# Scatters by source on GpSimd: the staged loop against a straight program with eight under way

### What is the reference?

```python
edge_index = jnp.stack([src, dst])
x = _layernorm(x + _L0_gnn_ref(x, edge_index, edge_attr_4, ...))   # attention, batch norm
x = _layernorm(x + _L1_gnn_ref(x, edge_index, edge_weight, ...))   # two graph convolutions
x = _layernorm(x + _L2_gnn_ref(x, edge_index, edge_weight, ...))   # mean of neighbours
x = _layernorm(x + _L3_gnn_ref(x, edge_index, edge_weight, ...))   # sums by the other endpoint

def _L3_gnn_ref(input, edge_index, edge_vals, weight, bias):
    support = jnp.matmul(input, weight)
    dst, src = (edge_index[0], edge_index[1])
    messages = support[src] * edge_vals[:, None]
    output = jax.ops.segment_sum(messages, dst, num_segments=input.shape[0])
    return output + bias
```

### Which lines change?

Before, the scatters went in groups of four. For each group GpSimd copied four columns of slots and four of records into one of two small buffers, waited for its own copies, and issued four scatters from the buffer; a group waited until the group two before it had landed. The groups ran in a loop. Now the program is straight, each scatter takes its slots and records where they lie in the large tiles, and each waits only for the one eight before it.

```diff
-    row, rec = s.sb("sc_row", [P, 2, SC_EACH], I32), s.sb("sc_rec", [P, 2, SC_EACH, REC_SRC])
-    landed = [s.sem(f"sc_landed{h}") for h in range(2)]
-    staged, issued = s.sem("sc_staged"), s.sem("sc_issued")
+    AHEAD = 8
+    landed = [s.sem(f"sc_landed{h}") for h in range(AHEAD)]
 
     def program(pool):
-        def group(g, h, again):
-            at = g * SC_EACH + (first + h) * SC_EACH
-            if again:
-
-                pool.wait_ge(landed[h], g * (SC_EACH * 8))
-            pool.tensor_copy(row[:, h, :], col(slots, at, SC_EACH))
-            pool.tensor_copy(rec[:, h, :, :], col(records, at, SC_EACH)).then_inc(staged, 1)
-            pool.wait_ge(staged, g + (h + 1))
-            pool.sem_inc(issued, 1)
-            for n in range(SC_EACH):
-                pool.indirect_dma_start(table, bass.IndirectOffsetOnAxis(row[:, h, n:n + 1], 0),
-                                        rec[:, h, n, :], None).then_inc(landed[h], 16)
-
-        assert groups % 2 == 0
-        for h in range(2):
-            group(0, h, False)
-        if groups > 2:
-            with pool.Fori(1, groups // 2) as i:
-                for h in range(2):
-                    group(i * 2, h, True)
-        for h in range(2):
-            pool.wait_ge(landed[h], groups // 2 * SC_EACH * 16)
+        count = groups * SC_EACH
+        for n in range(count):
+            j = first * SC_EACH + n
+            if n >= AHEAD:
+
+                pool.wait_ge(landed[n % AHEAD], n // AHEAD * 16)
+            pool.indirect_dma_start(table, bass.IndirectOffsetOnAxis(slots[:, j:j + 1], 0),
+                                    records[:, j, :], None).then_inc(landed[n % AHEAD], 16)
+        for h in range(AHEAD):
+            pool.wait_ge(landed[h], (count - h + AHEAD - 1) // AHEAD * 16)
     return program
```

### Where does the old version spend its time?

The page is one execution under the profiler, slowest core; times in us unless marked ns, Lnnn a source line. Parts: engine busy times, 40 slices in busy tenths (PEclk is TensorE's granted clock), DMA queues, the critical chain, the costliest instruction groups (busy, mean ns, idle before and its releaser), DMA issues. The chain is left out here.

```text
span 4429.1 us, 53980 instructions
## 1 busy us (share of the span) xinstructions
PE 3039.4 (69%) x11557; PEld 1586.6 (36%) x11558; DVE 1761.4 (40%) x4352; ACT 919.2 (21%) x2408; POOL 2849.0 (64%) x3191
## 2 busy tenths in 40 slices
PE   7677764477777565655567777776888887577774
PEld 6444442244444243333332222332333333232221
DVE  8466564666666661222221222263222234122223
ACT  3111111466666550000020000031000013000002
POOL 5677776666666676666656666666666667566663
PEclk8778777799999886677788999997999999799997
DMA  3211111366565062333326666643666651366664
GB/s 105 77 62 51 65 47 41 131 170 168 164 170 165 23 157 86 92 92 91 92 82 210 180 184 180 182 108 98 182 183 183 184 146 58 112 184 183 183 181 152
DMA packets 220017, 576.10 MB, mean 130 GB/s; under 512 B 63334, under 2 KB 67438, under 8 KB 219436
## 3 DMA queue, kind: packets, MB, share of 16 engines
q0 software_dynamic: 170144, 465.11, 37.3%
q1 hardware_dynamic: 49714, 109.17, 7.7%
HBM read 527.32 MB, written 46.77 MB: 130 GB/s over the span
## 5 line engine op out<-in xcount | busy, mean ns | idle before, releaser
L1673 PE MATMUL g_part<-g_rows,g_hot 128*128 x3328 | 1562.3, 615 | 622.0 <-issue 308.0
L1673 PEld LDWEIGHTS g_part<-g_rows,g_hot 128*128 128x128 f32 x3328 | 680.1, 218 | 1503.3 <-issue 1471.4
L1638 DVE TENSOR_SCALAR g_hot<-k_columns,k_rec 128x128 f32<-128x128 f32 x1248 | 352.7, 363 | 893.4 <-PE g_part L1673 535.7
L1232 POOL DMA_INDIRECT at_rows<-h_table,at_index x392 | 387.8, 989 | 240.9 <-ACTq L1258 131.1
L1294 PE MATMUL at_part<-at_rows,at_hot 128*128 x832 | 395.1, 559 | 181.7 <-DVE at_hot_first L1308 67.5
L1593 POOL DMA_INDIRECT g_rows<-hidden_scaled_w,k_rec x392 | 371.7, 948 | 207.0 <-issue 98.2
L1593 POOL DMA_INDIRECT g_rows<-support,rs_rec_src x392 | 371.6, 948 | 207.1 <-SPq L1581 97.1
L1593 POOL DMA_INDIRECT g_rows<-x_w_neigh,k_rec x392 | 372.6, 951 | 205.0 <-issue 96.2
L1593 POOL DMA_INDIRECT g_rows<-x_scaled_w,k_rec x392 | 372.5, 950 | 199.9 <-issue 109.8
L1622 ACT COPY k_acc<-g_part 128x512 f32<-128x512 f32 (+1 forms) x100 | 53.2, 532 | 2151.7 <-PE g_part L1673 1410.5
L675 POOL DMA_INDIRECT edges_by_dst<-fr_records,f_dst_slots x392 | 385.5, 984 | 167.6 <-issue 166.8
(11 more groups left out here) (419 smaller groups left out, 3533.5 us busy)
## 6 DMA issues: line engine op xcount, KB each, us to landing
f_rows<-low_rows SPq DMA_DIRECT2D x28, 896.0 KB
f_x_in<-in_x SPq DMA_DIRECT2D x25, 256.0 KB, 2.7
h_table<-f_h SPq DMA_DIRECT2D x25, 256.0 KB
gat_h_all<-h_table SPq DMA_DIRECT2D x5, 1280.0 KB
n_x<-in_x SPq DMA_DIRECT2D x25, 256.0 KB
x<-n_out SPq DMA_DIRECT2D x25, 256.0 KB
hidden_scaled_w<-k_acc SPq DMA_DIRECT2D x25, 256.0 KB
n_x<-x SPq DMA_DIRECT2D x25, 256.0 KB
```

Source lines behind the costliest of these rows:

```text
L1232: pool.indirect_dma_start(rows[:, n, 0:F], None, h_table, bass.IndirectOffsetOnAxis(index[:, h, n:n + 1], 0)).then_inc(gathered[n], 16)
L1638: dve.tensor_scalar(hot[:, j % RING, :], k.columns[:, 0:P], rec[:, j, R_LOCAL:R_LOCAL + 1], rec[:, j, R_W:R_W + 1], ALU.is_equal, ALU.mult ...
L1673: pe.matmul(part[:, bass.ds(tile[n] % BANKS, 1), 0:width].rearrange("p o f -> p (o f)"), hot[:, u % RING, :], rows[:, bass.ds(place[n], 1) ...
```

### What were the times without the change?

| what | value |
|---|---|
| time, median of 3 | 4431.98 us |
| profiled execution | 4431.33 us, span 4429.1 us |
| GpSimd (POOL) busy | 2849.0 us, 64% |
| TensorE (PE) busy | 3039.4 us, 69% |
| scatters L214, in passes n1 to n4 | 312, mean 1021 ns |
| scatters L214, in bn and in mx | 48, mean 1092 ns; 32, mean 1458 ns |
| copies L209 and L210, in n1 to n4 | 78 and 78, mean 259 and 232 ns |
| gathers L1593 of one aggregate, a straight program | 392, mean 948 ns |
| scatters L291 in front, a straight program | 25, mean 1361 ns |

### Faster or slower?

The kernel now needs 4.6% more time.

The changed kernel took 4637.38 us (median of 8, 4628.46 to 4643.88) beside 4431.42 us for the kernel before (median of 8). The ratio is 1.0464 (95% interval 1.045 to 1.0479): 206 us slower. The forecast was 4366 us, with a range of 4348 to 4386 us, and faster.

The account below looks back on a forecast made before the run. GpSimd's scatter pace was taken to bound five blocks, up to the tails where it works alone; savings of 7, 11, 11, 16 and 21 us in bn to n4 made 66 us, so 4432 - 66 = 4366 us, range 4348 to 4386 us.

Parts of the forecast that it names:

- GpSimd's own saving: In the scatter shares: four scatters take about 5.1 us without copies and their wait, not 5.92, saving 0.82 us a group.
- five blocks in which GpSimd ends last: bn, n1, n2, n3 and n4: only scatters run at their ends, so GpSimd's pace bounds the time there.
- the caps: Limits on each block's saving, how much earlier the others are done: bn 7 us, n1 11, n2 15, n3 16, n4 44.
- The sum: Savings over bn, n1, n2, n3 and n4 after limits: together 66 us, from 4432 to 4366 us.
- capped at 7: Block bn: could save 12 us, but the others are done only about 7 us earlier, so 7 us counts.
- capped at 11: Block n1: could save 18 us, but the others are done only about 11 us earlier, so 11 us counts.
- capped at 16: Block n3: could save 23 us, but the others are done only about 16 us earlier, so 16 us counts.
- The gathers' 948 ns and 0.30 us gap: Straight gathers at L1593 take 948 ns, so straight code and large tiles cost nothing; scatters within a group have 0.30 us gaps.
- the rival: Five blocks' 360 scatters: 1.66 us each against about 1.5 adds some 58 us, giving 4490 us; held unlikely, slower at 0.03.

Follow-up runs that it names:

- a break every fourth: The changed kernel with dummy copies of slots and records, and a wait for them, ahead of every fourth scatter: 4591.22 us, 1.0203 times the kernel before.
- narrow scatters: The kernel before with 144 additional straight scatters of 64 rows at the start of n4, on eight semaphores with waits: 4708.3 us in one execution.

### Why was the prediction wrong?

**The main cause.** Without the copies and waits GpSimd's scatters come at a mean pace of 1.28 to 1.32 us, and at that pace they hold up the other engines of the core, ScalarE and the hand-over from TensorE to it above all. In the last dense pass (n4) the other engines took 203.0 us for work that took 104.6 us before, and over five blocks this made the kernel 206 us slower. The same straight program, with dummy copies and a wait ahead of every third scatter to slow it to 1.48 us in n4 (1.53 us while the others worked), took 0.9999 times the kernel before (0.998 to 1.0019), and its other engines took 105.5 us in n4. The loop and the copies of the kernel before, with groups of eight so that the pace was 1.434 us, took 1.0184 times (1.0161 to 1.0207). So the pace is the cause, shown in both directions.

**Right: GpSimd's own saving.** The prediction had five blocks in which GpSimd ends last, and shares shorter by 12, 18, 11, 23 and 21 us in bn, n1, n2, n3 and n4 before the caps. They became shorter by 19.8, 18.3, 8.9, 23.2 and 23.3 us. Taking slots and records from large tiles costs nothing (1000 ns for a scatter in n1 to n4 after, 1021 before), and the wait for the scatter eight back never bites: packets are done 0.76 us after the instruction.

**Wrong: that the other engines' part of each block stays.** The sum took off at most the time for which GpSimd worked alone ("capped at 7", "capped at 11", "capped at 16"), with the others' ends as they were. They moved: from 98.0 to 159.9 us in n1, from 129.0 to 220.0 in n3. (The caps were also up to 4 us short, being read from stretches of 4 and 8 us: by the instructions the others ended 8.1, 15.4 and 18.7 us ahead of the last scatter in bn, n1 and n3, which would have made the forecast some 8 us faster and changed nothing else.) The forecast took scatters for background work that shares nothing with the passes. The trace before had a hint: over no 78 indirect DMAs in a row, some 110 us, had GpSimd averaged less than 1.40 us each, since copies, casts, landings or freed buffers always came between. The gathers' 948 ns and 0.30 us gap are the pace of a burst only. No row showed that 1.28 us could be kept up for 125 us beside busy engines.

**Wrong: the rival.** The strongest way to the other side had each scatter cost 1.36 us, as the 25 straight ones of the first stage do, with GpSimd's share longer, and the whole at 4490 us. The scatters stayed at 0.97 us at the median; the loss came from the side that no rival named.

**What the waits have to do with it: nothing.** The change with waits by groups of four on two semaphores took 1.0471 times the kernel before, and with no waits before the scatters it was 215 us slower (one execution), like the change itself.

**Not the straight program either.** Writing out the staged loop without any other change was 100 us slower (one execution), which looked like it; but in n4 the pace was 1.385 us instead of 1.542 us, and the loop at a like pace, 1.434 us with groups of eight, was slow too, its other engines at 162.3 us in n4.

**What of a scatter is the load.** Not its rows: scatters of 64 rows, one every 1.22 us, wrote 52 rows a us against 83 before and held up the others all the same. What stays the same for each is GpSimd's instruction, its completion, and the number of DMA packets: the 144 scatters of 64 rows added 4608 packets to the profile, 32 each, and a scatter of 128 rows has 32 as well. The page "DMA: Bandwidth & Descriptors" of the Trainium skill (the section on why a DMA increments its semaphore by 16) says that all 16 DMA engines post an increment for a transfer issued by GpSimd, whatever its shape; where the trace holds all of them, as for the first of each kind in n4, it has 16 for a scatter of 128 rows and 16 for one of 64. At 1.28 us that is 12.5 increments a us, at 1.48 us 10.8. No run parted the increments, the packets and the instruction from each other.

**Open: how this reaches the other engines.** The trace itself loses events: over the scatters of n4 it holds 13.5 increments by DMAs, those of the pass's stores among them, for each scatter in the kernel before, 10.6 with a break every third, 3.9 with a break every fourth and 2.7 in the change. The loss comes ahead of the hold-up: in the first 20 us of n4, while the others still ran freely, the change's trace holds 98 increments for 15 scatters, that of the kernel before 154 for 13. GpSimd's signal to itself was late too: behind the scatters of 64 rows its wait for its own copies took 2.5 to 8.6 us instead of 0.79 us. So what is held up isn't ScalarE alone. Every timed execution of this study was recorded, so it may be that the recording takes part in the hold-up, and that an unrecorded execution would lose less; that couldn't be tried. The page "NOTIFIC — the notification-queue block" of the Trainium skill (the section on overflow) says that the block which writes such records holds back their producers when its own buffers are full, and does not lose records inside. That would fit ScalarE's activations at one every 1.40 us, but no run here shows it, and the lost increments speak for a path where something is dropped. Other shared paths would fit as well.

### What carries over to other kernels?

A background share on GpSimd that ends last isn't free to be made faster: after such a change, look first at the length of the other engines' part of the same block, not at GpSimd's. Where scatters or gathers run beside busy engines, read their mean pace over 20 us and more, while those engines work; here 1.51 us for an instruction was harmless in n3 and 1.46 us in n4 was not. A break every third scatter cost nothing over the whole kernel, though n1 and n2 still lost by it, and no break cost 4.6%. And before a program is written out straight, ask what its loop was slowing down.

### What did the runs show of the hardware that was not expected?

- The hold-up comes late and goes late: 20 us after the first scatter in bn and 24 us in n4, and it ends 4 to 15 us after the last. After 174 us of narrow scatters it went on for over 60 us, beside scatters that came 2.0 us apart, slower than the harmless ones of the kernel before.
- It is steep in the mean pace of a share: in n4 the others' part went from 105.5 us at 1.480 us a scatter to 145.9 us at 1.446 and 193.3 us at 1.385.
- Gathers in the large stages came at 1.40 us over their fastest 78 in a row, and there too the trace lacks most increments (3.2 for each). They wait for the engines that they would hold up, so they may slow down with them; that, and whether those stages lose time to the same cause, was not tried.
- The engines are not hit alike, and GpSimd isn't spared: its wait for its own copies grew from 0.79 to 2.5 us and more behind the narrow scatters. In bn ScalarE's activations came 1.40 us apart instead of 0.29, while VectorE's, once released, followed each other as before (four in 1.14 us).
- A scatter of 64 rows takes GpSimd 896 ns, one of 128 rows 972 ns, so narrow ones save next to nothing.
- A starved TensorE also loses its clock: the granted clock was 0.59 in the 100 us of n4's hold-up and 1.00 in the 64 us behind it, with 0.5 the lower of its two levels (1.2 and 2.4 GHz).
